# A lookup whose exponentials all move to ScalarE and whose row buffers turn in fours sooner, and a first layer whose loads are put in another order

## The edit

In the lookup the power on GpSimd goes, and ScalarE takes every exponential: those of chunks 0 to 11 at fixed steps of the L3X work, the others after it. The fourth row buffer joins from chunk 6 on. At the start, the key weights and the first quarter megabyte of context are loaded first, then `x`, the constants, the second half of the first context piece and the other weights of L0X; the later context pieces are issued in turn with the token pieces. Engines wait for `x`, the constants and the weights apart, and the second pair of key products goes ahead of the query and gate projections.

```diff
-L0X = Fields([("Wq", KC * D), ("Wg", KC * D), ("Wkv", KC * 2 * D), ("Wo", KC * D), ("bg", D)])
+L0X = Fields([("Wk", KC * D), ("Wq", KC * D), ("Wg", KC * D), ("Wv", KC * D), ("Wo", KC * D), ("bg", D)])
...
         for j in range(B * 4):
             sp.dma_start(tokens[:, j, :, :].rearrange("p t d -> p (t d)"), env.dram["L0X_tokens"][j]).then_inc(s_tok[j], 16)
+            if j + 1 < B * 4:
+                env.load_context(sp, j + 1)
...
-        env.wait_weights(pe, "L0X")
...
-            env.wait_context(pe, b, 2 * t // 4 * 4)
+            if i == 0:
+                pe.wait_ge(env.s_first, 32)
+            else:
+                env.wait_context(pe, b, 2 * t // 4 * 4)
...
         keys(0)
+        pe.wait_ge(env.s_consts, 16)
         head.tensor(pe)
+        keys(1)
+        env.wait_weights(pe, "L0X")
         pe.wait_ge(head.s_xT, 1)
         project_T(L, bank_q, wq, head.xT).then_inc(s_q, 1)
         project(L, bank_g, wg, head.xT).then_inc(s_g, 1)
-        keys(1)
...
-    ring = [n % 3 for n in range(9)] + [(n + 3) % 4 for n in range(len(chunks) - 9)]
+    ring = [n % 3 for n in range(6)] + [(n + 3) % 4 for n in range(len(chunks) - 6)]
     last = len(chunks) - 1
-    LATE = 11
-    exp_step = {6: 1, 11: 3, 16: 5, 23: 7, 30: 9}
-    exp_behind = {(m + 2, TOP // 2 - 1): m for m in range(LATE) if m not in exp_step.values()}
+    exp_step = {3: 0, 5: 1, 7: 2, 9: 3, 11: 4, 15: 5, 18: 6, 20: 7, 23: 8, 26: 9, 28: 10, 31: 11}
...
-        def exp_z(m):
-            _, lo, hi = pieces[m]
-            pool.wait_ge(s_z, m + 1)
-            nc.gpsimd.tensor_tensor(ze[:, m % 3, lo:hi], per_e[:, lo:hi], zz[:, m % 3, lo:hi], ALU.pow).then_inc(s_ze, 1)
...
-                if (n, k) in exp_behind:
-                    exp_z(exp_behind[n, k])
...
-        for m in range(LATE, len(pieces)):
+        for m in range(len(exp_step), len(pieces)):
             exp_z(m)
...
-                sp.dma_start(env.x[:, :, :], dram["x"].rearrange("b p d -> p b d")).then_inc(env.s_start, 16)
-                sp.dma_start(env.consts[:, :], dram["consts"]).then_inc(env.s_start, 16)
-                if env.order[0] in PACKED:
-                    env.load_weights(sp, env.order[0])
-                for j in range(B * 4):
-                    sp.dma_start(env.ctxT[:, j // 4, j % 4, :, :],
-                                 dram["ctxT"][j].rearrange("p (k t) -> p k t", k=KC)).then_inc(env.s_ctx[j], 16)
-                sp.wait_ge(env.s_start, 32)
+                half, kw, n = S2 // 8, L0X.at["Wk"][1], L0X.n
+                first, slot = dram["ctxT"][0].rearrange("p (k t) -> p k t", k=KC), env.slot("L0X")
+                sp.dma_start(slot[:, 0:kw], dram["L0X"][:, 0:kw]).then_inc(env.s_first, 16)
+                sp.dma_start(env.ctxT[:, 0, 0, :, 0:half], first[:, :, 0:half]).then_inc(env.s_first, 16)
+                sp.dma_start(env.x[:, :, :], dram["x"].rearrange("b p d -> p b d")).then_inc(env.s_x, 16)
+                sp.dma_start(env.consts[:, :], dram["consts"]).then_inc(env.s_consts, 16)
+                sp.dma_start(env.ctxT[:, 0, 0, :, half:2 * half], first[:, :, half:2 * half]).then_inc(env.s_ctx[0], 16)
+                sp.dma_start(slot[:, kw:n], dram["L0X"][:, kw:n]).then_inc(env.s_w["L0X"], 16)
```

More of the change, by code:

```diff
@@ L383, in divide @@
         return i
-L0X = Fields([("Wq", KC * D), ("Wg", KC * D), ("Wkv", KC * 2 * D), ("Wo", KC * D), ("bg", D)])
+L0X = Fields([("Wk", KC * D), ("Wq", KC * D), ("Wg", KC * D), ("Wv", KC * D), ("Wo", KC * D), ("bg", D)])
 def pack_L0X(i):
-    return [tiles(i["L0_xattn_Wq"].T), tiles(i["L0_xattn_Wg"].T), tiles(i["L0_xattn_Wkv"].T),
+    wk, wv = np.split(i["L0_xattn_Wkv"].T, 2, 1)
+    return [tiles(wk), tiles(i["L0_xattn_Wq"].T), tiles(i["L0_xattn_Wg"].T), tiles(wv),
             tiles(i["L0_xattn_Wo"].T), every_row(i["L0_xattn_bg"])]
@@ L405, in layer_L0X @@
     wg = w("Wg").rearrange("p (k n) -> p k n", k=KC)
-    wkv = w("Wkv").rearrange("p (k n) -> p k n", k=KC)
+    wk, wv = (w(n).rearrange("p (k n) -> p k n", k=KC) for n in ("Wk", "Wv"))
     VW = LinearRead.VW
@@ L456, in keys @@
                 for k in range(KC):
-                    m = nc.tensor.matmul(bank_k[i % 3][:, u * D:(u + 1) * D], env.ctx(k, b, 2 * t + u), wkv[:, k, 0:D],
+                    m = nc.tensor.matmul(bank_k[i % 3][:, u * D:(u + 1) * D], env.ctx(k, b, 2 * t + u), wk[:, k, :],
                                          start=(k == 0), stop=(k == KC - 1))
@@ L478, in summary @@
                     nc.tensor.matmul(bank_s[b][:, c * VW:c * VW + P], mT[:, b, d, c * P:(c + 1) * P],
-                                     wkv[:, d, D + c * P:D + (c + 1) * P], start=(c == 0 and d == 0), stop=(d == KC - 1),
+                                     wv[:, d, c * P:(c + 1) * P], start=(c == 0 and d == 0), stop=(d == KC - 1),
                                      skip_group_check=True)
@@ L506, in _ @@
         L.begin(pool)
+        pool.wait_ge(env.s_consts, 16)
         head.gpsimd(pool)
@@ L512, in _ @@
         L.begin(act)
+        act.wait_ge(env.s_consts, 16)
         def exp_k(i):
@@ L566, in blocks @@
             read.blocks(dve, chain, b)
+        dve.wait_ge(env.s_x, 16)
         head.vector(dve, chain)
+        dve.wait_ge(env.s_consts, 16)
         k_min(0)
@@ L2227, in layer_L2F @@
     ze, wt = L.sb("z_exp", [P, 3, TOP]), L.sb("expert_weight", [P, 3, TOP])
-    per_e = L.sb("one_by_e", [P, TOP])
     names = ("dve_chain", "up_done", "up_pre0_ready", "up_pre1_ready", "up_exp_ready", "up_ready", "hT_done", "hT_ready", "h_done",
              "q_done", "q_copied", "sim_done", "sim_copied", "shifted", "softmax_exp", "experts_ready", "z_ready", "z_exp_ready",
-             "rows_used", "h_ready", "base_set", "z_exp_by_scalar")
+             "rows_used", "h_ready")
     (s_chain, s_up, s_pre0, s_pre1, s_ue, s_h1, s_h, s_hT, s_hn, s_q, s_qc, s_sim, s_simc, s_sh, s_se, s_idx, s_z, s_ze,
-     s_used, s_hnc, s_base, s_ze1) = (L.sem(n) for n in names)
+     s_used, s_hnc) = (L.sem(n) for n in names)
     s_rows = [L.sem(f"rows_gathered{r}") for r in range(NR)]
@@ L2237, in layer_L2F @@
     chunks = [(b, h) for b in range(B) for h in range(RH)]
-    ring = [n % 3 for n in range(9)] + [(n + 3) % 4 for n in range(len(chunks) - 9)]
+    ring = [n % 3 for n in range(6)] + [(n + 3) % 4 for n in range(len(chunks) - 6)]
     last = len(chunks) - 1
-    LATE = 11
-    exp_step = {6: 1, 11: 3, 16: 5, 23: 7, 30: 9}
-    exp_behind = {(m + 2, TOP // 2 - 1): m for m in range(LATE) if m not in exp_step.values()}
-    def on_scalar(m):
-        return m >= LATE or m in exp_step.values()
+    exp_step = {3: 0, 5: 1, 7: 2, 9: 3, 11: 4, 15: 5, 18: 6, 20: 7, 23: 8, 26: 9, 28: 10, 31: 11}
     pieces = [(n, 0, TOP) for n in range(last)] + [(last, 0, TOP // 2), (last, TOP // 2, TOP)]
@@ L2511, in _ @@
         head.gpsimd(pool)
-        nc.gpsimd.memset(per_e[:, :], float(np.exp(-1.0))).then_inc(s_base, 1)
         L.clear_previous(pool)
-        def exp_z(m):
-            _, lo, hi = pieces[m]
-            pool.wait_ge(s_z, m + 1)
-            nc.gpsimd.tensor_tensor(ze[:, m % 3, lo:hi], per_e[:, lo:hi], zz[:, m % 3, lo:hi], ALU.pow).then_inc(s_ze, 1)
-        pool.wait_ge(s_base, 1)
         for n, (b, h) in enumerate(chunks):
@@ L2628, in exp_z @@
             act.wait_ge(s_z, m + 1)
-            nc.scalar.activation(ze[:, m % 3, lo:hi], zz[:, m % 3, lo:hi], ACT.Exp, scale=-1.0).then_inc(s_ze1, 1)
+            nc.scalar.activation(ze[:, m % 3, lo:hi], zz[:, m % 3, lo:hi], ACT.Exp, scale=-1.0).then_inc(s_ze, 1)
         env.wait_weights(act, "L3X")
@@ L2765, in weighted_sum @@
             r = ring[n]
-            dve.wait_ge(s_ze1 if on_scalar(m) else s_ze, sum(on_scalar(k) == on_scalar(m) for k in range(m + 1)))
+            dve.wait_ge(s_ze, m + 1)
             chain(nc.vector.tensor_scalar(ze[:, m % 3, lo:hi], ze[:, m % 3, lo:hi], 1.0, None, ALU.add))
@@ L3646, in __init__ @@
         self.slots = [stack.enter_context(nc.sbuf_tensor(f"slot{j}", [P, SLOT], F32)) for j in range(2)]
-        self.s_start = stack.enter_context(nc.semaphore("x_and_consts_loaded"))
+        self.s_x, self.s_consts, self.s_first = (stack.enter_context(nc.semaphore(n)) for n in (
+            "x_loaded", "consts_loaded", "first_keys_and_context_loaded"))
         self.s_ctx = [stack.enter_context(nc.semaphore(f"context_loaded{j}")) for j in range(B * 4)]
@@ L3690, in prefetch, with load_context @@
         self.next = self.order[i] if i < len(self.order) else None
+    def load_context(self, sp, j):
+        sp.dma_start(self.ctxT[:, j // 4, j % 4, :, :],
+                     self.dram["ctxT"][j].rearrange("p (k t) -> p k t", k=KC)).then_inc(self.s_ctx[j], 16)
     def issue_prefetch(self, sp):
```

## The computation

```python
# L0X: query = layernorm(x), kv = context
q, gate = query @ Wq.T, sigmoid(query @ Wg.T + bg)
k, v = split(kv @ Wkv.T, 2)
q, k = feature(q), feature(k)            # where(x > 0, x + 1, exp(x)), 16 heads
out = (q @ sum(k^T v)) / (q @ sum(k) + eps) * gate @ Wo.T

# L2F: hidden_states = layernorm(x); h is 128 wide, 8 heads, 8 experts for each head
h = silu(hidden_states @ W_up.T + b_up) @ W_down.T + b_down
sc, indices = top_8_pairs(h @ W_q.T, keys)
de, ue = down_embed[indices], up_embed[indices]
z = einsum('btd,bthkd->bthk', h, de)
z = silu(z * softmax(sc))
out = einsum('bthk,bthkd->btd', z, ue)
```

## The kernel as it stood

| | |
|---|---|
| median of 3 runs | 1199.54 us (1197.32 to 1199.93) |
| the profiled execution | 1202.13 us, span 1199.6 us |
| busy, share of the span | PE 88%, VectorE 57%, ScalarE 41%, GpSimd 15% |
| chain that ended last | PE 71%, DVE 14%, POOL 6%, issue 4%, ACT 2%, DMA 2% |
| the gathers of the lookup (L2535) | 128, 133.0 us busy, mean 1039 ns, 63.2 us idle before them |

### Profiler output for the unedited kernel

The page is one execution under the profiler, slowest core; times in us unless marked ns, Lnnn a source line. Parts: engine busy times, 40 slices in busy tenths (PEclk is TensorE's granted clock), DMA queues, the critical chain, the costliest instruction groups (busy, mean ns, idle before and its releaser), DMA issues.

```text
span 1199.6 us, 23056 instructions
## 1 busy us (share of the span) xinstructions
PE 1059.4 (88%) x9433; PEld 747.6 (62%) x9433; DVE 685.6 (57%) x1528; ACT 486.1 (41%) x1091; POOL 179.2 (15%) x179
## 2 busy tenths in 40 slices
PE   6988899996996999999999998888999940787998
PEld 5866665665884555555555665676666630686776
DVE  3543257775336667666566652647567877556332
ACT  1111137773321344555555675533445420151332
POOL 0001300000001000000000000003776876010000
PEclk9998999997997999999999999999999975888999
DMA  9012300001202100000000000103544455005661
GB/s 382 25 52 106 122 3 2 2 2 54 119 1 92 76 1 2 2 1 2 2 2 2 2 2 30 58 13 101 143 134 144 128 138 140 16 1 203 228 224 57
DMA packets 16182, 84.38 MB, mean 70 GB/s; under 512 B 3152, under 2 KB 3664, under 8 KB 12368
## 3 DMA queue, kind: packets, MB, share of 16 engines
q1 hardware_dynamic: 7888, 57.75, 12.6%
q0 software_dynamic: 8192, 25.17, 7.5%
HBM read 82.65 MB, written 0.26 MB: 69 GB/s over the span
## 4 chain that ended last, share of the span: by engine, by line
PE 71%; DVE 14%; POOL 6%; issue 4%; ACT 2%; DMA 2%; POOLq 0%; SPq 0%; DVEq 0%; ACTq 0%
PE L2X_bank_ring L1788 7%; PE L2X_bank_ring L1804 7%; PE L2X_bank_read L1818 6%; POOL L2F_rows L2535 4%; PE L2X_bank_ring L1727 4%; PE L1X_banks_scores L916 3%; DVE x L2773 3%; PE L2X_bank_ring L1736 3%; PE L3F_bank_y L3414 2%; PE L0X_bank_k L457 2%; PE L1A_bank_qk L1181 2%; PE L0X_bank_moments L468 2%; PE L3F_bank_gate_up L3374 2%; PE L1X_bank_proj L893 2%; PE L1X_bank_read L932 2%
## 5 line engine op out<-in xcount | busy, mean ns | idle before, releaser
L2087 DVE TENSOR_REDUCE L2X_max_parts<-L2X_bank_ring 128x1 f32<-128x512 f32 x256 | 158.3, 683 | 85.7 <-PE L2X_bank_ring L1788 85.6
L1998 ACT ACTIVATE L2X_context_exp<-L2X_bank_ring 128x384 f32<-128x384 f32 (+1 forms) x384 | 144.1, 464 | 62.5 <-PE L2X_bank_ring L1804 59.6
L2535 POOL DMA_INDIRECT L2F_rows<-in_L2F_embed_dram,L2F_expert x128 | 133.0, 1039 | 63.2 <-issue 36.8
L1788 PE MATMUL L2X_bank_ring<-L2X_context_kT,L2X_q_masked 32*128 32x512 f32 x512 | 96.9, 630 | 0.0
L1024 ACT ACTIVATE L1X_probs<-L1X_clipped,L1X_drop,L1X_keep 128x1024 f32<-128x1024 f32 x64 | 77.6, 1237 | 30.7 <-DVE L1X_clipped L1084 23.5
L1084 DVE TENSOR_SCALAR L1X_clipped<-L1X_banks_scores 128x1024 f32<-128x1024 f32 x64 | 75.4, 1220 | 24.6 <-PE L1X_banks_scores L916 22.9
L1804 PE MATMUL L2X_bank_ring<-L2X_q_and_max,L2X_context_kT 32*128 32x384 f32 (+1 forms) x768 | 86.0, 498 | 0.0
L1818 PEld LDWEIGHTS L2X_bank_read<-L2X_context_exp,L2X_context_v_ones 128*32 128x32 f32 x2048 | 50.2, 109 | 43.7 <-issue 33.4
L1818 PE MATMUL L2X_bank_read<-L2X_context_exp,L2X_context_v_ones 128*32 128x128 f32 x2048 | 75.8, 277 | 1.1 <-ACT L2X_context_exp L1998 0.8
L2773 DVE SCALAR_TENSOR_TENSOR x<-L2F_rows,L2F_expert_weight,x 128x256 f32<-128x256 f32 x128 | 62.3, 487 | 4.6
L1788 PEld LDWEIGHTS L2X_bank_ring<-L2X_context_kT,L2X_q_masked 32*128 32x128 f32 x512 | 41.4, 183 | 24.1 <-issue 12.2
(11 more groups left out here) (634 smaller groups left out, 2065.3 us busy)
## 6 DMA issues: line engine op xcount, KB each, us to landing
L3F_expert_weights<-in_L3F_experts_dram SPq DMA_DIRECT2D x16, 1280.0 KB, 5.6
L1A_groups<-in_L1A_groups_dram SPq DMA_DIRECT2D x3, 1536.0 KB, 9.7
ctxT<-in_ctxT_dram SPq DMA_DIRECT2D x8, 512.0 KB, 10.6
L0X_tokens<-in_L0X_tokens_dram SPq DMA_DIRECT2D x8, 512.0 KB, 15.0
slot<-in_L1A_dram SPq DMA_DIRECT2D x1, 3584.0 KB, 11.7
slot<-in_L0F_dram SPq DMA_DIRECT2D x1, 3072.0 KB, 10.1
slot<-in_L2A_dram SPq DMA_DIRECT2D x1, 3072.0 KB, 10.6
slot<-in_L2F_dram SPq DMA_DIRECT2D x1, 2476.5 KB, 9.1
```

The source lines that it names most:

```text
L1788: nc.tensor.matmul(bank[:, :], qm[32 * g:32 * g + 32, b, c, j, :], cT[32 * g:32 * g + 32, s % 3, blk * 512:(blk + 1) * 512], start=True, s ...
L1998: nc.scalar.activation(ex[:, n % NE, g, 0:width(s)], bank_of(s_e, done(n) + g + 1)[:, 0:width(s)], ACT.Exp, scale=SCALE).then_inc(s_e, 1)
L2087: nc.vector.tensor_reduce(parts[:, j, g, blk:blk + 1], bank_of(s_ft, n)[:, :], AX, ALU.max).then_inc(s_ft, 1)
L2535: pool.indirect_dma_start(out=rows[:, r, k, :], out_offset=None, in_=env.dram["L2F_embed"], in_offset=bass.IndirectOffsetOnAxis(idx[:, b, ...
```

## A guess before measuring

The prediction took GpSimd's gathers to bound the lookup and TensorE the first layer after its first moments. Savings of 17 us in the lookup and 5 us at the start, together 22 us, gave 1177.5 us, range 1173 to 1185 us.

## On the chip

Run time went down by 1.7%.

The changed kernel took 1181.26 us, the median of 4 runs (1175.97 to 1183.99); the kernel before took 1199.74 us, the median of 4 runs beside it (1197.32 to 1203.01). The ratio is 0.983, with a 95% interval of 0.981 to 0.985. The profiled execution took 1181.36 us, with a span of 1179.2 us where it was 1199.6 us before.

What follows compares the result with a forecast made beforehand.

Steps and rivals of the forecast that it cites:

- GpSimd paces the lookup: In the lookup, GpSimd's gathers set the pace: TensorE and ScalarE finish the L3X steps by about 965 us, last gather 1014.99 us.
- The powers are worth their own 10.1 us: In the lookup, taking six powers of 1.68 us each off GpSimd saves 10.1 us; VectorE waited 17.4 us for them.
- The 1.34 us ahead of chunk 4: In the lookup, GpSimd's wait for a row buffer not yet free, counted as a 1.3 us saving of its own.
- The 6.09 us ahead of chunk 8 go with the earlier fourth buffer: In the lookup, GpSimd's 6.09 us wait goes, since chunk 8 then needs only the buffer of chunk 4.
- The sum for the lookup: Lookup saving: 10.1 + 6.1 + 1.3, less about 0.5 showing again at the early chunks, is 17 us.
- Neither ScalarE nor VectorE gets a new wait: In the lookup, each z is ready before its exponential's step and each exponential before VectorE wants it: no new wait.
- The rival: In the lookup, VectorE waits some 3 us in twelve chunks, 36 us against 22 won: 1213 us; slower had chance 0.03.
- The start gives 5 us: At the kernel's start, first product near 4.5 us, projections near 11 us, first moments near 17 instead of 22.28 us.
- What is won at the start reaches the end: From the first moments TensorE paces the layer, and the start's 5 us adds to the lookup's saving, as layers follow one another.

## Review

### Why the prediction was right, and where it missed

The main cause of the gain is the lookup, where GpSimd's stream of 128 gathers sets the time. With the change it runs from the first gather to the last in 169.4 us instead of 187.4 us, because six powers and the waits for row buffers are gone from it. With the lookup part alone the kernel took 1183.55 us, 0.983 of the 1203.45 us of the kernel before on that chip; the whole change measured 0.983, and 0.987 when it was timed again on another chip.

- **GpSimd paces the lookup.** Right. Before the change TensorE is through with the next layer's 32 context tiles at about 967 us, 48 us before the last gather, and in the changed kernel no gather is preceded by more than 0.31 us of idle time once the stream has begun.
- **The powers are worth their own 10.1 us.** Right in mechanism, a little small. With only the exponentials moved to ScalarE, the gathers took 174.7 us from first to last, 12.6 us less, and the kernel 1190.75 us (0.989). The idle time ahead of chunk 8 stayed at 6.10 us: it wasn't lengthened to swallow the powers removed ahead of it, as it would have been if VectorE and the buffers had set the pace there. The 1.34 us ahead of chunk 4, which the sum had as a term of its own, went with the powers. One reading was wrong, without harm to the sum: VectorE waited 15.5 us for five of the powers, not 17.4 us for six, and the other 1.9 us were a wait for ScalarE.
- **The 6.09 us ahead of chunk 8 go with the earlier fourth buffer.** Right. With only the ring changed, chunk 8 began 6.2 us sooner without idle time, and the kernel took 1196.80 us (0.995). There was room: in the changed kernel the indices for chunk 8 are ready at 908.1 us and its first gather starts at 910.45 us. The sum for the lookup was 17 us, and 18.0 us were measured between the gathers; over the four traces with the whole lookup part it is 16.8 to 19.2 us.
- **Neither ScalarE nor VectorE gets a new wait.** Right. Nobody waits for an exponential after the change. An exponential took 0.21 us on ScalarE, a power 1.68 us on GpSimd. The rival, in which VectorE waits some 3 us in each of twelve chunks and the kernel takes 1213 us, did not come.
- **The start gives 5 us.** Wrong: 2.2 us at the first moments. The failed step is that with little loaded ahead the first product of the first layer can begin near 4.5 us and the query projection near 11 us. They began at 5.41 and 14.88 us. The forecast followed the key weights and the context, and gave the constants behind them no term. The constants, now fourth in the queue of loads, landed at 2.51 + 6.8 = 9.3 us instead of 1.24 + 3.9 = 5.1 us, and the layer norm of x needs them. TensorE stood idle for 1.8 us ahead of the turning of x, and then the second keys took 3.17 us instead of 1.89 us. With x and the constants loaded first the moments began at 18.60 us, 1.5 us sooner, though the first product began 1.6 us later.
- **What is won at the start reaches the end.** It reaches the second layer; behind that it is not shown. The second layer (L0A) began at 84.2 to 84.4 us in the three traces with the loads and first layer of the change, and at 85.0 to 88.9 us in the four with those of the kernel before, 2.3 us later on average. The two traces of the kernel before and the changed kernel alone show only 0.8 us of the 2.2 us, because the last eight products of the first layer took 1.99 us in the one and 3.20 us in the other; but they took 2.18 to 3.67 us in the other three traces of the kernel before's first layer. Behind that, two layers that no kernel here changed took 49.4 to 55.6 us in eight traces: least where the granted clock from 70 to 140 us was 0.98, most where it was 0.88. The loads and the first layer alone measured 0.993, and on top of the lookup part they added nothing that the two timings of the whole change show. What they are worth by themselves at the end stays open, as does what sets where the clock falls.

The forecast of 1177.5 us was 3.8 us under the median of 1181.26 us. The start gave 2.8 us less than its term and the lookup 1.0 us more; the other 2 us are not explained, and the four runs of the changed kernel lie 8 us apart.

In the first 12 us of the changed kernel 869 packets were under 2 KB, against 348 before, and from 4 to 8 us the queues moved 279 and 284 GB/s, against 443 and 410 GB/s. The Trainium skill, "Perfetto Trace Analysis", DMA Optimizations, says that small DMAs, under 2 KB, have a significant cost for each transfer. The traces here don't settle whether that made the constants late. With x and the constants loaded first, 883 packets were under 2 KB in the same time, the queues moved 360 and 411 GB/s in the same two stretches, and the constants landed 3.9 us after their issue, as before the change. So the place in the queue made them late; why the queues moved less in the changed kernel stays open.

### What to carry to other kernels

Where one engine issues a steady stream of gathers that sets the time, every small operation between two of them counts in full, and may count again through the buffers that it helps to free; move it to an engine that has room, and read the row of who waited for its result. A wait that is left behind need not grow when work ahead of it goes: here the wait of 6.09 us ahead of chunk 8 stayed as long without the powers, because what it waited for was paced by the same gathers. A run of each part alone tells it. When loads are put in another order to start one engine sooner, follow what the next step on that engine needs; the load pushed back may be that one. And a gain of 2 us early in a kernel can't be read from its total when an untouched stretch differs by 6 us between runs, nor from one pair of traces; read it at the place where it arises, in every trace that has the same code there.

### What the runs showed of the hardware

- A power of 128 x 8 numbers took 1.68 us on GpSimd; the exponential of as many took 0.21 us on ScalarE.
- ScalarE's table load moved, though no line of the diff names it. In the kernel before it ran at 6.53 us, while the engine had nothing to do. In the changed kernel, which adds a wait for the constants ahead of ScalarE's first operation, it ran at 12.16 us, after that operation's input was ready, and put its 1.28 us ahead of the first copy. The four traces without that wait have it at 6.5 to 6.8 us, the four with it at 11.3 to 12.5 us. In the changed kernel TensorE was busy then; with the constants first, TensorE waited 0.39 us for that copy. The two rows:

```profile
6.53 1.28 ACT L261 ACT_TABLE_LOAD   x1 [6.53 <-PEq L3702]
```

```profile
12.16 1.28 ACT L261 ACT_TABLE_LOAD   x1 [12.16 <-PE L0X_bank_xT L279]
```

- The granted clock of the same code differed between traces: from 70 to 140 us it was 0.88 to 0.98 in the four traces with the loads and first layer of the kernel before, and 0.88 to 0.98 in the three with those of the change, which is a mixture of stretches at 2.4 GHz and at 1.2 GHz. The first of the layers in that stretch took 20.1 us at 1.00 and 24.0 us at 0.79. The Trainium skill, "TensorE: Matmul & The Clock Gate", Part 1, says that the monitor behind the clock runs freely, so that the place of a change depends on its phase when the kernel starts. The eight traces agree with that as far as they go; none of them shows the monitor itself.
- The first eight products of the changed kernel (5.41 to 9.19 us) took 3.8 us and eight of the same size later on 1.9 us, while the granted clock read 1.00 in both stretches. So that row alone doesn't tell that products run at full pace.
